# Graph attention on eight cores: order of ScalarE's values, means and squares, and place of one feature load

**Profiler page.** One profiled execution on the slowest core, in us unless ns is written; L12 is line 12 of the kernel. 1 busy time (PEld: TensorE's weight loads), 2 busy tenths in 40 slices (PEclk: granted clock), 3 DMA queues, 4 the chain that ended last, 5 costly groups with the idle time before them and its releaser, 6 DMA issues.

```text
span 201.7 us, 4693 instructions; the slowest of 8 cores (199.5 to 201.7 us)
## 1 busy us (share of the span) xinstructions
PE 194.5 (96%) x1710; PEld 170.7 (85%) x1710; DVE 165.8 (82%) x488; ACT 158.2 (78%) x366; POOL 23.0 (11%) x23
## 2 busy tenths in 40 slices
PE   8997999999999999999999999999999999999991
PEld 8997888878888888888888888888888888888871
DVE  0499988799999999999999999999999666015564
ACT  2688889889989999999999999979999400026653
POOL 1031822030300120030003000200300000000000
PEclk9999999999999999999999999999999999999999
DMA  7899999999999997997999889765540000000112
GB/s 123 199 371 289 224 327 343 341 340 335 312 338 314 336 302 231 315 299 275 276 309 304 296 258 356 237 257 200 193 167 5 0 0 3 0 0 29 52 52 78
DMA packets 7941, 43.80 MB, mean 217 GB/s; under 512 B 880, under 2 KB 1904, under 8 KB 3184
## 3 DMA queue, kind: packets, MB, share of 16 engines
q1 hardware_dynamic: 7776, 43.26, 67.7%
q10 hardware_dynamic: 144, 0.26, 0.6%
HBM read 42.47 MB, written 1.05 MB: 216 GB/s over the span
## 4 chain that ended last, share of the span: by engine, by line
PE 70%; DVE 12%; DMA 10%; ACT 4%; issue 2%; SPq 1%; DVEq 0%; ACTq 0%
PE acc L1068 23%; PE acc L1065 23%; PE acc L1066 22%; DMA arena<-adj_columns 6%; DMA x_own<-x_own_pairs 4%; DVE arena L774 4%; DVE dot_out L714 3%; DVE arena L762 2%; PE acc L1097 1%; ACT arena L470 1%; ACT act_out L490 1%; DVE stats L674 1%; DVE out_rows_sb L917 1%; SPq L384 1%; ACT arena L504 1%
## 5 line engine op out<-in xcount | busy, mean ns | idle before, releaser
L1065 PE MATMUL acc<-arena 128*128 128x257 f16 x512 | 138.4, 272 | 1.7 <-DVE arena L774 1.6
L1066 PE MATMUL acc<-arena 128*128 128x257 f16 x512 | 138.6, 272 | 0.0
L1068 PE MATMUL acc<-arena 128*128 128x257 f16 x512 | 138.3, 275 | 0.0
L774 DVE SCALAR_TENSOR_TENSOR arena<-r_bc,u_word,arena 128x1024 f32<-128x1024 f32 (+1 forms) x65 | 82.1, 1263 | 4.9 <-PE acc L1068 4.8
L470 ACT ACTIVATE arena<-arena 128x1024 bf16<-128x1024 int32 x64 | 66.5, 1042 | 1.1 <-DMA arena<-adj_columns 1.1
L1065 PEld LDWEIGHTS acc<-arena 128*128 128x128 f16 x512 | 50.4, 98 | 9.4 <-DVE arena L774 3.1
L1066 PEld LDWEIGHTS acc<-arena 128*128 128x128 f16 x512 | 49.6, 97 | 7.5
L1068 PEld LDWEIGHTS acc<-arena 128*128 128x128 f16 x512 | 49.7, 97 | 6.5
L762 DVE SCALAR_TENSOR_TENSOR arena<-arena,value_scale 128x256 f16<-128x256 f32 x64 | 30.1, 481 | 2.5 <-ACT arena L521 2.5
L521 ACT ACTIVATE arena<-arena,value_scale 128x256 f16<-128x256 f32 x64 | 30.0, 494 | 1.3 <-DVE value_scale L743 1.2
L447 POOL TENSOR_TENSOR rstd<-var_eps,neg_half 128x8 f32<-128x8 f32 (+1 forms) x9 | 15.5, 1722 | 114.5 <-DVE var_eps L703 110.4
(11 more groups left out here) (73 smaller groups left out, 103.0 us busy)
## 6 DMA issues: line engine op xcount, KB each, us to landing
arena<-adj_columns SPq DMA_DIRECT2D x31, 1024.0 KB, 7.4
arena<-x_nodes SPq DMA_DIRECT2D x6, 1024.0 KB, 10.2
x_own<-x_own_pairs SPq DMA_DIRECT2D x4, 256.0 KB, 6.5
arena<-adj_columns SPq DMA_DIRECT2D x2, 512.0 KB, 10.0
arena<-x_nodes SPq DMA_DIRECT2D x2, 512.0 KB, 14.5
out_rows<-out_rows_sb SPq DMA_DIRECT2D x8, 128.0 KB, 1.8
score_sb<-w_columns_attn ACTq DMA_DIRECT2D x1, 258.0 KB, 6.1
w_sb<-w_rows SPq DMA_DIRECT2D x1, 256.0 KB, 8.8
```

The costliest lines, as they stand in the source:

```text
L774: nc.vector.scalar_tensor_tensor(out=word[:, j % WORD_RING, rows], in0=r_bc[:, rows], scalar=u_word[:, j:j + 1], in1=mask[:, j % MASK_RING ...
L1065: nc.tensor.matmul(sums, high, value_high, start=(j == 0), stop=False)
L1066: last = nc.tensor.matmul(sums, rest, value_high, start=False, stop=False)
L1068: last = nc.tensor.matmul(sums, high, value_rest, start=False, stop=(j == TILES - 1))
```

**Old kernel.**

- time, median of 3: 203.47 us (203.4 to 203.89)
- profiled execution's own time: 203.49 us
- its span, slowest core (core 6): 201.7 us
- spans of cores 0 to 7: 200.5, 200.4, 200.9, 201.1, 200.9, 201.1, 201.7, 199.5 us
- TensorE busy: 194.5 us (96%)
- VectorE busy: 165.8 us (82%)
- ScalarE busy: 158.2 us (78%)
- load queue: 43.26 MB, 67.7% of the span

**Reference program.**

```
h = max(layernorm(x), 0)              # x: 8192 x 256, float32
g = h @ W;  s1 = g @ a1;  s2 = g @ a2 # W: 256 x 256
e = leaky_relu(s1[:, None] + s2[None, :], 0.2)
e = where(adj > 0, e, -9e15)          # adj: 8192 x 8192, int32
out = x + elu(softmax(e, axis=1) @ g)
```

**Patch.** The features of the third group (`load_x(2)`) are issued behind the seventh adjacency pair instead of the sixth. In the first group the value of tile 5 moves up behind that of tile 4, and 6 and 7 move up one word; the exponentials of the second part come one mask and one mean later. From the second group on ScalarE makes the values of a word ahead of the means, not behind them. The measuring of the third group, in the second group, moves to its third and fourth words on both engines.

```diff
-        HIGHS_FIRST = ((), (4,), (5,), (6,), (7,), (), (), ())
+        HIGHS_FIRST = ((), (4, 5), (6,), (7,), (), (), (), ())
-        ACT_MEASURED_IN = (((),) * GROUP,) + (((0,), (1,), (2,), (3,), (), (), (), ()),) * (GROUPS - 1)
-        MEASURED_IN = (((),) * GROUP, ((), (4,), (5,), (6, 7), (), (), (), ())) \
+        ACT_MEASURED_IN = (((),) * GROUP, ((), (), (0, 1), (2, 3), (), (), (), ())) \
+            + (((0,), (1,), (2,), (3,), (), (), (), ()),) * (GROUPS - 2)
+        MEASURED_IN = (((),) * GROUP, ((), (), (4, 5), (6, 7), (), (), (), ())) \
             + (((4,), (5,), (6,), (7,), (), (), (), ()),) * (GROUPS - 2)
...
                 load_adj(m)
-                if m % per_group == 1 and 2 <= m // per_group + 1 < GROUPS:
-                    load_x(m // per_group + 1)
+                n = m // per_group + 1
+                if 2 <= n < GROUPS and m % per_group == (2 if n == 2 else 1):
+                    load_x(n)
...
             mean_by_act(1, 1)
-            exps(1)
             make_mask(3)
             mean_by_act(1, 2)
+            exps(1)
             mean_by_act(1, 3)
...
+                    for i in HIGHS_IN[g][k]:
+                        value_high(g, i)
                     if n < GROUPS:
                         for i in ACT_MEASURED_IN[g][k]:
                             mean_by_act(n, i)
-                    for i in HIGHS_IN[g][k]:
-                        value_high(g, i)
-                    if n < GROUPS:
                         for i in ACT_MEASURED_IN[g][k]:
                             squares_by_act(n, i)
```

**Forecast.** The prediction took TensorE's back-to-back matmuls to bound the kernel, with only idle gaps to gain: 0.30 + 0.08 = 0.38 us off the slowest core, 203.47 - 0.38 = 203.1 us, 8 times in 10 between 202.4 and 204.0 us.

**Outcome.** About level: a run takes 0.38% less time than it did.

| | before | after |
|---|---|---|
| median of 9 runs, taken side by side | 203.73 us (203.13 to 204.14) | 202.87 us (202.58 to 203.25) |
| profiled execution's own time | 203.49 us | 202.87 us |
| its span, slowest core | 201.7 us (core 6) | 201.1 us (core 1) |

The ratio is 0.9962, with a 95% interval of 0.9945 to 0.9979: 0.38% faster, 0.77 us (203.73 x 0.0038); the two medians are 0.86 us apart. That lies in the stated range and on the forecast side, at twice the forecast 0.38 us. The same changed kernel, timed twice more beside the kernel before, gave 0.9958 and 0.9954.

A forecast was written before the change was run, and what follows sets the result against it.

The forecast's parts named there:

- the stated range: Whole kernel: measured time between 202.4 and 204.0 us, 8 times in 10, around a forecast of 203.1 us.
- TensorE bounds the kernel, and its gaps where the change acts are what can come off: From the first words on, TensorE's matmuls run back to back; only idle gaps, small where the change acts, can come off.
- The size, 0.30 + 0.08 = 0.38 us: Core 6, the slowest: idle TensorE time of 0.30 us at 41 to 45 us and 0.08 at 53 to 60 goes.
- The other cores cap the gain at 0.8 us: Core 2, without gaps, spans 200.9 us against 201.7 on the slowest, so at most 0.8 us can come off.
- Which waits make the words late: VectorE's waits for ScalarE's values at 28.94 us (0.58), 31.27 (0.57) and 38.85 (1.06) made the next words late.
- VectorE gains about 1 us by 39 us: After the change VectorE should run about 1 us ahead at 39 us, more than TensorE's 0.30 us gap.
- Values come first, and so help: ScalarE took a mean before its values, ahead of VectorE's 1.06 us wait at 38.85 us; after the change values come first.
- The way to the other side, features that land too late: Features land after second group's third word wants them; ScalarE and VectorE stand about 1 us: 204.4 us. Slower by over 0.3%: 0.16.
- The chances: Whole kernel: faster by over 0.3% with chance 0.30, within 0.3% with 0.54, slower by over 0.3% with 0.16.

**Why the prediction held its range, and which of its steps failed.**

**The main cause.** In the kernel before, the third group's features lay on the load queue ahead of the seventh adjacency pair, and ScalarE wanted them ahead of the second group's first values. On four of eight cores it stood 0.5 to 1.2 us for them, and VectorE then stood 1.1 to 2.1 us for the values. On those four cores alone TensorE's stream of matmuls, from the first matmul on a word to the first transpose of a mean, was 0.9 to 1.6 us longer than on the rest. With just the load moved behind the seventh pair and the measuring moved to the third and fourth words, the kernel took 0.9971 of the time before, and on another chip 0.9947, where the whole change took 0.9954. Neither edit does it alone: with only the measuring later the ratio was 1.0013, since ScalarE then stood 1.05 to 3.15 us for the adjacency pair; with only the load later it was 1.0145, since it stood 1.8 to 4.4 us for the features.

**TensorE bounds the kernel, and its gaps where the change acts are what can come off.** Right. The gaps between 41 and 45 us went, and on six of eight cores the stream fell to, or stayed at, about 159.7 us. On the other two, cores 3 and 7, late words came up at 53 to 60 us.

**The size, 0.30 + 0.08 = 0.38 us.** This is the term that was mis-sized: 0.77 us came off the time. The prediction took idle time as the loss. On core 6 the idle time is 0.38 us, but its stream took 160.75 us against 159.7 on a core without such stalls, so the loss was 1.05 us. One matmul is printed 0.27 us long while they start 0.11 us apart, so the first 0.16 us of a stall hide under the length of the one before. Four words were late on this core, by 0.46, 0.08, 0.24 and 0.14 us, together 0.92, and only 0.30 and 0.08 us of that were printed as idle. The count agrees: between 41 and 60 us core 6 has 165 matmuls before, and a core without stalls 174; nine at 0.11 us are 1.0 us. The Trainium skill, in Perfetto Trace Analysis, section Identifying the Most-Contended Engine, says that matmul busy share "is not a good measure of how close you are to roofline"; the trace agrees, with 96% both before and after.

**The other cores cap the gain at 0.8 us.** Right in kind, and it kept the time inside the range. The slowest span fell by 0.6 us, from 201.7 to 201.1, though core 6 had lost 1.05: after the change the slowest is core 1, which has no late word past 24 us and only started its stream at 18.77 us, 0.47 us later than core 6 had. So two errors pulled opposite ways, a loss priced at a third of its size and a cap that was left out of the sum. That the sum missed by no more than 0.4 us is partly luck.

**Which waits make the words late.** The prediction put the gaps down to three waits of VectorE, two in the first group (0.58 and 0.57 us) and one at the second group's first values (1.06 us). Only the third counts. The two waits stood in the kernel before on all eight cores (once as 0.44 us), also on the four that lost nothing; the third stood only on the four that did.

**VectorE gains about 1 us by 39 us.** Right and somewhat low: on core 6 its first rest of a value in the second group began 20.55 us after the first matmul of the stream before (38.85 - 18.30) and 18.86 us after it after the change (36.38 - 17.52), 1.7 us earlier.

**Values come first, and so help.** This step failed. In the second group's first word there are no means any more for the values to overtake. In its fourth word values first made ScalarE stand 0.95 us for VectorE's scales with two means behind. With the two main edits and values first, the kernel had a gap near 58 us on all eight cores and took 0.9996 of the time before; with the same two edits and means first, timed on the same chip, it had none and took 0.9971. So values first alone gave back about 0.5 us. With the whole change a gap near 58 us was left on one to three cores in three profiles.

**The first group's edits.** Alone they moved nothing: 0.9996. VectorE's two waits of 0.58 and 0.57 us went, and it then stood longer in the second group, where transfers set the time. Beside the two main edits with means first they moved nothing either, 0.9972 with them and 0.9971 without. They pay only for values first: with values first the mean loss of the stream was 0.47 us without them and 0.09 to 0.17 us with them in three profiles, and the ratio 0.9996 without and 0.9954 to 0.9962 with them, though on other chips. On core 1 ScalarE made the two values that wait for the scales 28.98 us after the start of the stream without them and 28.60 us with them, 0.38 us earlier, and the late word was 0.42 us late; that the one pays for the other fits, but no run varies that lead by itself.

**The way to the other side, features that land too late.** It did not come to pass: ScalarE waited for no features on any core. Such a wait is real, though: with the load moved and the measuring left where it was the kernel took 205.95 us. On its slowest core about 1.6 us of what the stream lost were not the wait but TensorE's granted clock, which was 0.53 from 42 to 45.4 us, right after the stall.

**The chances.** Within 0.3% was called the likeliest, with 0.54; the measured 0.38% lies just outside, and its interval, 0.21 to 0.55%, holds both sides of 0.3%. The loss priced too low is why the chances leaned to the smaller change.

**What to carry to other kernels.**

To price stalls in a back-to-back matmul stream, compare the time of the same fixed stretch of matmuls between a core that stalls and one that doesn't, or count matmuls; printed idle time gave 0.38 us for 1.05. A fixed stretch prices what a core lost; what the kernel gains is less when the next core started later. When an in-order engine stands for a transfer, look at what lies behind it both in its own list and on the load queue, and move the load and its first use together: one alone gained nothing or lost 1.45%. And work whose input is ready should go ahead of work that waits: means first filled a wait of 0.95 us that values first left open.

**What the runs showed of the hardware that was not expected.**

**Neighbouring cores load at unequal rates for a while.** The kernel before, 15 to 25 us, all cores (the last column is GB/s):

```profile
core 4: us, , PEclk, DMA share, GB/s
15.00:25.00 10.00, 1.00 1.00 353
core 5: us, , PEclk, DMA share, GB/s
15.00:25.00 10.00, 1.00 0.97 262
core 6: us, , PEclk, DMA share, GB/s
15.00:25.00 10.00, 1.00 1.00 261
core 7: us, , PEclk, DMA share, GB/s
15.00:25.00 10.00, 1.00 1.00 358
```

In each of the pairs 0/1, 2/3, 4/5 and 6/7 one core moved 261 to 277 GB/s and the other 353 to 363, while later, from 25 to 41 us, all moved 327 to 335. The four slow cores, 0, 3, 5 and 6, are the four on which ScalarE stood for the features and TensorE's stream lost time. Neither holds in every profile. With the first group's edits alone only core 2 was slow (275 GB/s), cores 6 and 7 moved 365 and 360, and ScalarE stood for the features on cores 0, 2, 5 and 6. So the slow start is not shown to be what makes the features late, and why one core of a pair is slower was not tried. The Trainium skill, in HBM Reference, section Specifications (TRN2), says that the two cores of a domain share its bandwidth and that each gets about 358 GB/s with both streaming. The 365 and 360 GB/s of cores 6 and 7 agree with it; the 261 and 358 of the same two cores in the kernel before do not, so the share is not even at every moment.

**TensorE's clock fell after a stall of 3.4 us.** With the load alone moved later, core 6 had no matmul for 3.40 us. Its granted clock was then 0.53 from 42 to 45.4 us, close to the lower of the two levels, 1.2 GHz, and 1.00 again from 46 to 50 us; matmuls started 0.21 us apart and then 0.11. Core 3 of the same run was idle for 2.59 us and kept a granted clock of 1.00. The stalls of the kernels before and after, 0.7 us and less past 24 us, brought no such loss.

**The kernel before was not equally slow in all comparisons.** Its median was 203.66, 203.73 and 203.99 us in three comparisons and 202.83 us in two others, while the changed kernel took 202.77 to 202.90 in all of its three. The comparisons whose chip is known each ran on a chip of their own, so that it is the chip and not the occasion is likely and not shown. The difference of 0.6% is larger than the gain of this change, so parts and whole had to be compared on one chip.
